# Attention and MLP block: the second MLP product of 13 of 16 token groups formed from seven half-size products

## The edit

In the last 13 groups a pair of units (chunk c and chunk c + 16 of the same group) gives a 2 x 2 arrangement of activation blocks: two token tiles by two chunks. Against it stands a 2 x 2 arrangement of W2 blocks: the two chunks by the two halves of the output columns. Strassen's scheme forms the product from seven chains of 16 matmuls of 512 columns instead of eight (m = 1 to 7), with 10 additions or subtractions of banks into the residual instead of 4. VectorE forms the four sums of activation blocks (combine), GpSimd the two differences (differ). The ReLUs of these groups are on ScalarE. The five blocks of W2 for products 1 to 5 are built once, partly on GpSimd (build), written to DRAM (ws), and read back for each group through a ring of four buffers (load_ring): 12 loads a group, as each group goes through the chunks in the reverse order of the one before. The sums of W2 for products 6 and 7 stay in SBUF (kept). The seven chains use five banks: four of psO and one of the two that attention had. Products follow the first product by 12 slots and more, at 3.1 a slot and then, for products 6 and 7, faster.

```diff
...
+G0 = 3
+NS = NG - G0
+HALF = NCF // 2
+S0 = G0 * NCF
+RING = 8
+SRING = 7
+ZRING = 20
+WRING = 4
+TAIL = 13
+LEAD = 12.0
+RATE = 3.1
...
-UNITS += [(g, c) for g in range(2, NG) for c in range(NCF)]
+UNITS += [(g, c) for g in range(2, G0) for c in range(NCF)]
+def pair_at(k, i):
+    return i if k % 2 == 0 else HALF - 1 - i
+UNITS += [(g, pair_at(g - G0, i) + HALF * half) for g in range(G0, NG)
+          for i in range(HALF) for half in range(2)]
...
-    return 4 <= u < RELU_ACT and u % 2 == 0
+    return u >= S0 or (4 <= u < RELU_ACT and u % 2 == 0)
...
+def products(k):
+    ends = range(TAIL, HALF)
+    order = [(m, i) for i in (0, 1) for m in (1, 2, 5)] + [(m, i) for i in (0, 1) for m in (3, 4)]
+    order += [(m, i) for i in range(2, TAIL) for m in (1, 2, 5, 3, 4)]
+    order += [(m, i) for m in (3, 4) for i in ends]
+    order += [(m, i) for m in (2, 5) for i in (*ends, "o")] + [(1, i) for i in ends]
+    n = len(order)
+    order += [(m, i) for i in range(12) for m in (6, 7)]
+    order += [(m, i) for m in (6, 7) for i in (12, 13, 14, 15, "o")]
+    slow = n / RATE
+    fast = (32 - slow) / (len(order) - n)
+    for j, (m, i) in enumerate(order):
+        at = LEAD + (j / RATE if j < n else slow + (j - n) * fast)
+        yield S0 + 32 * k + int(at), m, i
+PRODUCTS_AT = {}
+for _k in range(NS):
+    for _slot, _m, _i in products(_k):
+        PRODUCTS_AT.setdefault(_slot, []).append((_k, _m, _i))
+CHAINS = (3, 4, 2, 5, 1, 6, 7)
+CHAIN_LAST = {3: HALF - 1, 4: HALF - 1, 2: "o", 5: "o", 1: HALF - 1, 6: "o", 7: "o"}
+OUT_ORDER = {3: ((0, 1, 1),), 4: ((1, 0, 1),), 2: ((1, 1, -1), (1, 0, 1)),
+             5: ((0, 0, -1), (0, 1, 1)), 1: ((1, 1, 1), (0, 0, 1)),
+             6: ((1, 1, 1),), 7: ((0, 0, 1),)}
+NOUT = 10
+OUTS = [(m, tt, h, sign) for m in CHAINS for tt, h, sign in OUT_ORDER[m]]
+LAST_OUT = {(tt, h): max(j for j, o in enumerate(OUTS) if o[1:3] == (tt, h))
+            for tt in range(2) for h in range(2)}
+LAST_SLOT = max(PRODUCTS_AT) + 1
...
+    ws = dram("ws", [HALF * 128, 5 * 512], BF16, kind="Internal")
...
+        chain_bank = {1: psO[0], 2: psO[1], 5: psO[2], 3: psO[3], 6: psO[3], 4: psA[1], 7: psA[1]}
...
+        def w2_cols(c, h):
+            return W2_sb[:, c * D + h * 512:c * D + (h + 1) * 512]
+        def kept(m, c):
+            at = (c if m == 6 else HALF * 2 + c) * 512
+            return W2_sb[:, at:at + 512]
+        def acts_of(n):
+            at = 8 * D + (n % RING) * 512
+            return W2_sb[:, at:at + 512]
+        def sums_of(n):
+            at = 12 * D + (n % SRING) * 512
+            return W2_sb[:, at:at + 512]
+        WoS_sb = W2_sb[:, 12 * D + SRING * 512:16 * D]
+        def differ_of(n):
+            r = n % ZRING
+            return X[3][:].bitcast(BF16)[:, r * 256:(r + 1) * 256] if r < 8 else rb[r - 8][:]
+        stage = X[4][:].bitcast(BF16)
+        def ring_block(c, b):
+            j = c % WRING
+            if j < 3:
+                at = 24 * D + (j * 5 + b) * 512
+            elif b < 4:
+                return stage[:, b * 512:(b + 1) * 512]
+            else:
+                at = 24 * D + 15 * 512
+            return W2_sb[:, at:at + 512]
+        def pair_done(n):
+            k, i = divmod(n, HALF)
+            return (s_pairs, TAIL * k + i + 1) if i < TAIL else (s_chain, 7 * k + 5)
+        def differ_done(n):
+            k, i = divmod(n, HALF)
+            return (s_zfree, 3 * k + i // 4 + 1) if i < 12 else (s_chain, 7 * k + 7)
+        def acts_out(k, m):
+            return s_chain, 7 * k + CHAINS.index(m) + 1
+        def outs_before(k):
+            return EVICTS + NOUT * k
...
+            def product(k, m, i):
+                n = HALF * k + i if i != "o" else None
+                c = pair_at(k, i) if i != "o" else None
+                bank = chain_bank[m]
+                phase = (1, 2, 5, 3, 4)
+                if (m, i) in ((1, 0), (1, 1)) or (m == 1 and 2 <= i < TAIL) or (m == 3 and i >= TAIL):
+                    e.wait_ge(s_sums, n + 1)
+                    e.wait_ge(l_ring[c % WRING], 16 * RING_LOADS[n])
+                if m == 6 and i != "o":
+                    e.wait_ge(s_differ, n + 1)
+                if k == 0 and (m, i) == (6, 0):
+                    e.wait_ge(s_kept[7], HALF)
+                    e.wait_ge(s_wos, 1)
+                if i == 0:
+                    if m == 6:
+                        e.wait_ge(s_evict, outs_before(k) + 1)
+                    elif m == 7:
+                        e.wait_ge(s_evict, outs_before(k) + 2)
+                    elif k > 0:
+                        done = {1: 8, 2: 4, 5: 6, 3: 9, 4: 10}[m]
+                        e.wait_ge(s_evict, outs_before(k - 1) + done)
+                    elif m == 4:
+                        e.wait_ge(*bank_emptied(A_LAST))
+                    else:
+                        e.wait_ge(s_evict, EVICTS)
+                if i == "o":
+                    g = G0 + k
+                    tt, h = {2: (1, 0), 5: (0, 1), 6: (1, 2), 7: (0, 2)}[m]
+                    e.wait_ge(s_o, 2 * g + 2)
+                    lhs = o_fm[g % 2][:, tt * 128:(tt + 1) * 128]
+                    rhs = WoS_sb if h == 2 else Wo_sb[:, h * 512:(h + 1) * 512]
+                elif m >= 6:
+                    lhs = differ_of(n)[:, (m - 6) * 128:(m - 5) * 128]
+                    rhs = kept(m, c)
+                else:
+                    at = {1: 1, 2: 3, 5: 0, 3: 0, 4: 3}[m] * 128
+                    lhs = (acts_of(n) if m in (3, 4) else sums_of(n))[:, at:at + 128]
+                    rhs = ring_block(c, phase.index(m))
+                mm = e.matmul(bank[:], lhs, rhs, start=(i == 0 and m < 6),
+                              stop=(i == CHAIN_LAST[m]), skip_group_check=True)
+                if i == CHAIN_LAST[m]:
+                    mm.then_inc(s_chain, 1)
+                elif m == 4 and i < TAIL:
+                    mm.then_inc(s_pairs, 1)
+                elif m == 7 and i in (3, 7, 11):
+                    mm.then_inc(s_zfree, 1)
...
+                for key in PRODUCTS_AT.get(slot, []):
+                    product(*key)
...
+            def combine(n):
+                u = S0 + 2 * n + 1
+                acts = acts_of(n)
+                ap = acts.ap
+                e.wait_ge(s_relu_act, RELU_NO[u])
+                if n >= SRING:
+                    e.wait_ge(*pair_done(n - SRING))
+                else:
+                    e.wait_ge(s_kept[6], 12 + n // 2 + 1)
+                row = ap[0]
+                twice = bass.AP(acts.tensor, acts.offset, [list(row), [128, 2], [0, 2], [1, 128]])
+                other = bass.AP(acts.tensor, acts.offset + 256,
+                                [list(row), [0, 2], [128, 2], [1, 128]])
+                e.tensor_tensor(sums_of(n).rearrange("p (a b c) -> p a b c", a=2, b=2), twice,
+                                other, ALU.add).then_inc(s_sums, 1)
+            def keep(m, c):
+                row = c if m == 6 else HALF + c
+                if m == 6:
+                    if c == 0:
+                        e.wait_ge(l_plain, 16 * 8)
+                    e.wait_ge(s_build, 3 * (c + 1))
+                else:
+                    e.wait_ge(s_build, 3 * (c // 2 + 1))
+                if c > 0:
+                    e.wait_ge(s_kept[m], c)
+                e.wait_ge(s_second, TURN_DONE[TURN_CALL[NCF * (G0 - 1) + row]])
+                e.tensor_tensor(kept(m, c), w2_cols(row, 0), w2_cols(row, 1),
+                                ALU.add).then_inc(s_kept[m], 1)
+            def outs(k, m):
+                for j, (mm, tt, h, sign) in enumerate(OUTS):
+                    if mm != m:
+                        continue
+                    tile = 2 * (G0 + k) + tt
+                    buf = RES_X[tile]
+                    before = [jj for jj in range(j) if OUTS[jj][1:3] == (tt, h)]
+                    e.wait_ge(*acts_out(k, m))
+                    if before:
+                        e.wait_ge(s_evict, outs_before(k) + before[-1] + 1)
+                    else:
+                        e.wait_ge(l_b2[buf], 16 * B2_NO[tile])
+                    cols = X[buf][:, h * 512:(h + 1) * 512]
+                    e.tensor_tensor(cols, cols, chain_bank[m][:],
+                                    ALU.add if sign > 0 else ALU.subtract).then_inc(s_evict, 1)
...
+                    if slot >= S0 + 3 and (slot - S0) % 2 == 1:
+                        combine((slot - S0 - 3) // 2)
                     unit(slot)
-                elif slot == NU:
-                    relu(NU - 1)
+                elif slot == NU + 1:
+                    combine(HALF * NS - 1)
...
+                if slot == S0 + 10:
+                    e.wait_ge(s_kept[6], HALF)
+                    e.tensor_tensor(WoS_sb, Wo_sb[:, 0:512], Wo_sb[:, 512:D],
+                                    ALU.add).then_inc(s_wos, 1)
+                if slot >= BUILD + 8 and slot % 2 == 0 and (slot - BUILD - 8) // 2 < HALF:
+                    keep(6, (slot - BUILD - 8) // 2)
```

(171 more changed lines are left out.)

23 lines of the change are left out of this document (13 added, 10 removed).

## What the kernel has to compute

```python
xn = _layernorm(x)
# attention, one head of 128, causal
Q, K, V = xn @ Wq, xn @ Wk, xn @ Wv
attn = softmax(mask(Q @ K.T * 128 ** -0.5)) @ V @ Wo
# MLP: 1024 -> 4096 -> 1024
hidden = xn @ W1 + b1
phase = cos(theta) * w_real + sin(theta) * w_imag
q = hidden + phase * (w_imag * sin(theta + hidden * 0.1)) * 0.1
ffn = relu(q) @ W2 + b2
out = x + attn + ffn
```

## Baseline

| | |
|---|---|
| time, median of 3 runs | 1019.44 us (1017.46 to 1020.71) |
| the profiled execution: time, span of its slowest core | 1020.36 us, 1018.8 us |
| spans of the 8 cores | 1014.1 to 1018.8 us |
| TensorE busy, granted clock of that core | 999.6 us (98%), 0.997 |
| VectorE busy | 617.1 us (61%) |
| ScalarE busy | 395.4 us (39%) |
| GpSimd busy | 77.8 us (8%) |
| DMA | 98.94 MB, mean 97 GB/s |

### Profiler output for the unedited kernel

One profiled execution on the slowest core, in us unless ns is written; L12 is line 12 of the kernel. 1 busy time (PEld: TensorE's weight loads), 2 busy tenths in 40 slices (PEclk: granted clock), 3 DMA queues, 4 the chain that ended last, 5 costly groups with the idle time before them and its releaser, 6 DMA issues.

```text
span 1018.8 us, 22472 instructions; the slowest of 8 cores (1014.1 to 1018.8 us)
## 1 busy us (share of the span) xinstructions
PE 999.6 (98%) x7341; PEld 686.2 (67%) x7341; DVE 617.1 (61%) x1585; ACT 395.4 (39%) x740; POOL 77.8 (8%) x122
## 2 busy tenths in 40 slices
PE   7999999999999999999999999999999999999998
PEld 6666566676676766667666676766667676676765
DVE  4667666656666566665565665665566656655544
ACT  2334542434444344443334443334443534434221
POOL 5700010000001000000000000000000100000000
PEclk9999999999999999999999999999999999999999
DMA  8999952522415334253422316232342532414321
GB/s 171 170 177 177 170 96 104 117 77 74 91 64 129 88 90 72 76 121 94 97 68 84 78 63 121 81 103 43 115 84 77 129 88 63 100 42 103 105 42 42
DMA packets 89664, 98.94 MB, mean 97 GB/s; under 512 B 62032, under 2 KB 62160, under 8 KB 89552
## 3 DMA queue, kind: packets, MB, share of 16 engines
q1 hardware_dynamic: 76448, 61.82, 21.9%
q0 software_dynamic: 12384, 34.61, 21.3%
q10 hardware_dynamic: 720, 1.08, 0.3%
HBM read 84.02 MB, written 16.78 MB: 99 GB/s over the span
## 4 chain that ended last, share of the span: by engine, by line
PE 89%; DMA 5%; DVE 2%; issue 1%; POOL 1%; ACT 1%; SPq 0%; DVEq 0%; ACTq 0%; POOLq 0%
PE psO L619 41%; PE psW L506 41%; DMA W_sb<-w 4%; PE psA L518 3%; PE psA L573 1%; PE psA L544 1%; PE psA L528 1%; PE psO L597 1%; DMA X<-x 1%; DVE X L774 1%; POOL W_sb L943 1%; DVE u L705 0%; POOL W_sb L935 0%; ACT ss L846 0%; DVE bn L664 0%
## 5 line engine op out<-in xcount | busy, mean ns | idle before, releaser
L506 PE MATMUL psW<-xn,W_sb 128*128 128x256 bf16 x4048 | 518.3, 273 | 7.3 <-DVE u L705 4.8
L619 PE MATMUL psO<-W_sb,rb 128*128 128x512 bf16 x2048 | 506.3, 380 | 4.1 <-DMA W_sb<-w 3.5
L506 PEld LDWEIGHTS psW<-xn,W_sb 128*128 128x128 bf16 x4048 | 393.5, 98 | 139.5 <-issue 12.6
L846 ACT ACTIVATE ss<-psW,ph_sb 128x256 bf16<-128x256 f32 x506 | 236.2, 473 | 568.5 <-PE psW L506 565.1
L705 DVE SCALAR_TENSOR_TENSOR u<-ss,Rp_sb,psW 128x256 f32<-128x256 bf16 x506 | 242.1, 479 | 274.4 <-ACT ss L846 273.2
L619 PEld LDWEIGHTS psO<-W_sb,rb 128*128 128x128 bf16 x2048 | 199.7, 98 | 173.4 <-issue 7.9
L694 DVE TENSOR_SCALAR rb<-u,fp_sb 128x256 bf16<-128x256 f32 x506 | 178.1, 352 | 62.8 <-DVE u L705 58.4
L949 POOL TENSOR_TENSOR rs<-rs,fp_sb 128x1 f32<-128x1 f32 x32 | 19.8, 618 | 583.0 <-DVE rs L668 583.0
L774 DVE TENSOR_TENSOR X<-psO,X 128x512 f32<-128x512 f32 x96 | 60.4, 683 | 4.7 <-PE psO L619 4.6
L956 POOL DMA_DIRECT2D X<-b2rep x32 | 28.8, 898 | 300.3 <-DMA X<-x 285.0
L724 DVE TENSOR_SCALAR_CACHE_REDUCE lg<-psA 128x512 f32<-128x512 f32 (+2 forms) x74 | 43.9, 593 | 0.1
(11 more groups left out here) (66 smaller groups left out, 275.7 us busy)
## 6 DMA issues: line engine op xcount, KB each, us to landing
X<-x SPq DMA_DIRECT2D x56, 512.0 KB, 4.6
X<-b2rep POOLq DMA_DIRECT2D x32, 512.0 KB, 5.8
out<-X SPq DMA_DIRECT2D x64, 256.0 KB, 2.2
W_sb<-w POOLq DMA_DIRECT2D x40, 256.0 KB, 30.6
W_sb<-w POOLq DMA_DIRECT2D x12, 512.0 KB, 74.6
X<-x ACTq DMA_DIRECT2D x4, 256.0 KB, 8.2
X<-x SPq DMA_DIRECT2D x4, 256.0 KB, 8.0
Wqkv_sb<-wqkv POOLq DMA_DIRECT2D x1, 768.0 KB, 25.6
```

The source lines that it names most:

```text
L506: mm = e.matmul(bank[:, 0:GT], w1_block(c, k), xn[g % 3][:, k * GT:(k + 1) * GT], start=(k == 0), stop=(k == NCD - 1), skip_group_check=True)
L619: mm = e.matmul(psO[i][:], rb[RB_OF[u]][:, tt * 128:(tt + 1) * 128], W2_sb[:, c * D + h * 512:c * D + (h + 1) * 512], start=begins and u = ...
L846: e.activation(sines_of_unit(u), bank_of_unit(u)[:, 0:GT], AF.Sin, scale=0.1, bias=ph_sb[:, c:c + 1]).then_inc(s_sin, 1)
```

## Forecast, written ahead of the run

The prediction took TensorE to bound the kernel where the change acts. It summed 1019 - 44 (matmuls saved) + 9 (bunched work) + 4 (loads) + 3 (block building) = 991 us, range 971 to 1022 us.

## Timing with the edit

Change in run time: +14.8%.

The changed kernel takes 1170.13 us (median of 4 runs, 1163.57 to 1175.99) against 1019.22 us: ratio 1.148, 95% interval 1.1408 to 1.1551. It is slower by 151 us, outside the predicted range and on the other side of no change.

What follows compares the result with a forecast made beforehand.

Steps and rivals of the forecast that it cites:

- The saving of 44 us for 208 matmuls of 512 columns: TensorE, last 13 groups: 16 of 132 matmuls a group go, all on the path; gain 42 to 51 us, taken as 44.
- The price of the loads: W2 blocks from DRAM, 12 loads of 0.66 MB a group: four buffers absorb most; 4 us charged over all groups.
- this way to lose: DRAM loads or VectorE's bunched evictions hold units back 4 us in each of 13 groups: 1030 us; slower by over 0.3%: 0.16.
- The 0.7 us a group, 9 us in all: Bunched work: softmax holding ScalarE while sines are due, eight evictions within about six units, one attention bank left; 9 us charged.
- The 3 us for building the blocks once: Building the W2 blocks on GpSimd, charged once at 3 us.
- The average load of VectorE and ScalarE: Per group, VectorE about 40 and ScalarE 39 us busy of 57, both under TensorE on average.

## Looking back

### Why the prediction was wrong

The main cause: the blocks of W2 that are read back from DRAM, 12 loads of 0.66 MB in each group, fill the DMA engines just where products 1 to 5 need the blocks, and TensorE waits for them. With the blocks never read back after the first four, the kernel took 1077.14 us in place of 1170.13; with half the bytes in each of these loads, 1081.55. That is 93 of the 151 us that the change cost. The trace of the changed kernel shows the same: in one group 25 us of full DMA engines at 267 to 380 GB/s, then almost nothing, and in all 72.6 us of waits of matmuls for these blocks, which fell to 4.2 where they are not read back.

Point by point:

- **The saving of 44 us for 208 matmuls of 512 columns was right as a saving of TensorE's work.** In the changed kernel's last stretch such matmuls that wait for nothing start 0.215 us apart, and 208 of them are 44.7 us:

```profile
1163.26 0.38 PE L815 MATMUL psO<-W_sb,rb 128*128 128x512 bf16 x1
1163.47 0.38 PE L815 MATMUL psA<-W_sb,rb 128*128 128x512 bf16 x1
1163.69 0.38 PE L815 MATMUL psO<-W_sb,rb 128*128 128x512 bf16 x1
1163.90 0.38 PE L815 MATMUL psA<-W_sb,rb 128*128 128x512 bf16 x1
```

TensorE's busy time shows less of it: 966.9 us with the blocks not read back, a short softmax and a light building of the blocks, against 999.6 us before, 33 us. Each matmul is recorded as 0.38 us long, so the last one before every gap counts for more than its 0.215 us, and more of the time there is at the half clock (16 us in place of 6).

- **The price of the loads is the step that failed.** The prediction put them into about 35 us of each group, "where the sum is near one", held that "four buffers should absorb most of that", and charged 4 us over all groups. Its own numbers did not say so: 28 us of loads and 0.33 to 0.38 of 35 us for the rest are 40 to 41 us of the engines in 35, 5 to 6 us too much in a group, 60 to 82 us in 13. The share was in fact 1.01 to 1.19 in five windows of 5 us, and the term was 93 us in place of 4, 7 us a group. The loads took a median of 7.3 us to land where loads of half the bytes took 4.4, and others were late with them (x took 7.5 us to land in place of 4.6). A ring of four buffers can cover one late load; that it cannot cover twelve with no slack between them is the reading that fits, but no run changed the ring's depth. A second part stands in the trace and was not taken apart: the last loads of the group shown were issued behind a transpose whose issue held SyncE's queue for 4.85 us, and landed when the engines were no longer full. The DMA page of the Trainium skill ("DMA: Bandwidth & Descriptors", section "Measured (HBM→SBUF, 128 partitions, SWDGE, issued from GpSimd)") gives about 358 GB/s to each of two cores that stream from the same memory. Here one window was above that, at 380 GB/s, and the other four below, at 267 to 312; no run tells a limit of the memory from one of the engines.

- **The prediction had named this way to lose, at half its price and outside its range.** Loads that do not keep up, or bunched evictions, were to cost 4 us a group, 52 us, and give 1030 us, where the range ended at 1022. The loads alone cost 7 us a group.

- **The 0.7 us a group, 9 us in all, for a softmax that holds ScalarE, for bunched evictions and for the one attention bank were too little by a factor of five.** A softmax over 2,048 keys holds ScalarE for 4.7 us (504.61 to 509.30 us in the trace): two table loads of 1.28 us and 2.00 us of exponentials. The sines wait behind it, so VectorE's hidden sum, which frees a bank for TensorE, comes late. Before the change four matmuls of 512 columns followed each unit, the program put more of them into just these slots, and TensorE waited 4.8 us for the hidden sum in the whole kernel. With about three a unit, in slots that were not fitted to the softmax, it waited 54.8 us. Taking the exponentials and table loads out of ScalarE gave only 17 us while the blocks were read back, but 46.5 us when they were not. That the softmax is the cause is shown; why it hurts now and did not before is argued. The change also moved the ReLUs, 498 ns each, to ScalarE, and left attention one bank, and no run put either back.

- **There was no term for the clock.** Before, the longest wait was 2.5 us and the mean clock 0.997. After, stands of some microseconds were followed by stretches at the half level: the mean clock was 0.66 in the 5 us behind a stand of 3.1 us for the hidden sum, where eight matmuls of 256 columns took 1.86 us in place of 1.04, and 96 us were at the half level in all, worth 48. So a microsecond of waiting cost about 1.3: in the kernel without the loads the waits fell by 68 us and the slow clock's cost by 22. The Trainium skill ("TensorE: Matmul & The Clock Gate", section "Part 1: The HAM clock gate") says that the default state is throttled and activity releases it, with the same two levels; this trace agrees.

- **The 3 us for building the blocks once were 22.** The group of the building took 83.6 us in place of 61.6. With loads and softmax already out of the way, narrowing 44 of GpSimd's 48 operations gave 17.7 us. GpSimd's wide operations take 1.27 us each and, worse, stretch VectorE's: its ReLUs took 651 ns in place of 352, one scaling of 1,024 probabilities 4.06 us. The Trainium skill ("GPSIMD Engine Reference", section "8. Key points") says that GpSimd shares its SBUF interfaces with VectorE, with contention for instructions of VectorE that run in a 2-port mode or have two inputs in SBUF. Here the sum of two tiles in SBUF grew from 436 to 978 ns, and the hidden sum, which reads PSUM, stayed at 474 to 479 ns, which agrees; whether the ReLUs run in a 2-port mode no view shows.

- **GpSimd's differences of activations had no term, and needed none that can be measured.** Left out, the kernel took 1161.73 us, with an interval that overlaps that of the whole change.

- **The average load of VectorE and ScalarE was forecast well** (40 and 39 us a group) and was not the point: in windows of 70 us, about a group, ScalarE was busy for 35 to 38 us and VectorE for 34 to 41. Both were limits only in bunches.

Taken out one after the other, the steps are 1170.13 - 93.0 (loads) - 46.5 (softmax) - 17.7 (building) = 1012.99 us; in another order each would have another size. Against 1019.2 - 44.7 = 974.5 us, 38 us are left. The traces show where they may lie, but no run took them apart: 17.0 us from the last sine to the end in place of 8.7, because the products follow by 12 slots and more; 68.9 us in place of 61.6 for the building group; 16.2 us of waits for the hidden sum, and 4.8 us for the logits of attention, which has one bank left; and at a clock of 0.992 2 x 0.008 x 1011.0 = 16 us at the half level. Nor does any run keep both a full softmax and the full traffic on a schedule fitted to them, so it stays open what such a schedule could give back.

### What to carry to other kernels

- Operands that are traded from SBUF to DRAM to save TensorE's work have to be costed in the stretch in which they are loaded, at the pace of that stretch. If the share forecast for that stretch is over one, the transfers set the pace; here a ring of four buffers did not change that. Spreading the same loads over the whole group, a deeper ring, and a place for them ahead of the transposes are the first things to try; no run here tried them.
- When matmuls are taken out of a kernel in which TensorE covered other engines' long operations, count what covers them afterwards, slot by slot, and add the clock: here waits that fell by 68 us took another 22 us of slow clock with them.
- A cost taken out alone shows only what the next limit leaves of it: the short softmax was worth 17 us with the blocks read back for each group, 46.5 us without.

### What the runs showed of the hardware

- Full DMA engines: five windows of 5 us at a share of 1.01 to 1.19 moved 267 to 380 GB/s. Loads of 640 KB landed in a median of 7.3 us; in the kernel with loads of 320 KB in their place it was 4.4 us.
- The issue of a transposing DMA took up to 5.3 us of SyncE's queue (probabilities; median 1.5 us) in the changed kernel, at most 2.5 us before it.
- TensorE's clock record holds two values, 1.0 and 0.5: 96 us at the half level in 22 stretches, mostly behind stands of 2 to 4.5 us; with the blocks never read back 52 us, before the change 6.
- GpSimd's 512-column bf16 additions and subtractions beside VectorE: ReLU from SBUF to SBUF (256 columns) 651 ns in place of 352, sum of two bf16 tiles of 512 columns 978 ns in place of 436 with narrow operations, one scaling of 1,024 columns 4,056 ns. The hidden sum, which reads PSUM, did not change (474 ns; 478 before).
- GpSimd's 256-column differences of activations, one in each two units, weigh less: the mean normalisation of a token tile rose from 840 to 1038 ns.
